# A fusion kernel at the start of its attention heads: last values by two queues, a projection moved, eight filler products, three loops written out

**Profile.** The page is one execution under the profiler, slowest core; times in us unless marked ns, Lnnn a source line. Parts: engine busy times, 40 slices in busy tenths (PEclk is TensorE's granted clock), DMA queues, the critical chain, the costliest instruction groups (busy, mean ns, idle before and its releaser), DMA issues.

```text
span 687.1 us, 17422 instructions
## 1 busy us (share of the span) xinstructions
PE 616.9 (90%) x5097; PEld 421.6 (61%) x5098; DVE 391.2 (57%) x1428; ACT 387.9 (56%) x744; POOL 279.6 (41%) x328
## 2 busy tenths in 40 slices
PE   5988899888988999999999999889999999999970
PEld 5776685667663222222222223669999999999970
DVE  0446867776574155555555653755666666666650
ACT  0223438443446999999999997334444444444430
POOL 3122333222333135555555544522455444444551
PEclk9999999999998999999999999979999999999995
DMA  8989999900024645555555244399899999989934
GB/s 314 422 262 338 330 332 319 317 12 1 12 80 90 176 108 164 145 156 152 149 153 152 62 72 135 132 283 264 241 239 246 242 246 243 244 233 246 242 50 80
DMA packets 75555, 132.00 MB, mean 192 GB/s; under 512 B 34219, under 2 KB 60252, under 8 KB 74236
## 3 DMA queue, kind: packets, MB, share of 16 engines
q1 hardware_dynamic: 60156, 114.56, 54.3%
q0 software_dynamic: 11712, 14.19, 11.2%
q10 hardware_dynamic: 3648, 2.75, 1.2%
HBM read 105.53 MB, written 58.42 MB: 239 GB/s over the span
## 4 chain that ended last, share of the span: by engine, by line
PE 64%; ACT 14%; DVE 8%; issue 6%; POOL 3%; another core or an unknown queue 2%; DMA 1%; ACTq 0%; POOLq 0%; DVEq 0%; SPq 0%
PE ps L1082 13%; PE ps L1111 9%; PE ps L944 9%; PE ps L1092 7%; PE ps L931 7%; ACT mid L1274 6%; ACT big L1274 4%; PE ps L754 2%; PE ps L763 2%; ACT big L1209 2%; DVE mid L1400 1%; POOL rstd L552 1%; PE ps L870 1%; PE ps L852 1%
## 5 line engine op out<-in xcount | busy, mean ns | idle before, releaser
L1274 ACT ACTIVATE mid<-ps 128x1536 f32<-128x1536 f32 x108 | 152.0, 1458 | 15.3 <-PE ps L931 14.0
L931 PE MATMUL ps<-mid 52*128 52x512 f16 x432 | 87.1, 391 | 14.2 <-ACT mid L1274 8.6
L1082 PE MATMUL ps<-big 128*128 128x128 f32 x756 | 98.5, 280 | 0.7 <-DVE big L1709 0.5
L1082 PEld LDWEIGHTS ps<-big 128*128 128x128 f32 x756 | 91.4, 193 | 4.9 <-issue 1.0
L694 POOL DMA_INDIRECT out<-big,mid x34 | 53.3, 1569 | 99.6 <-ACT mid L1319 72.1
L944 PE MATMUL ps<-mid 128*32 128x384 f32 x864 | 85.9, 500 | 0.4 <-issue 0.4
L1310 ACT ACTIVATE big<-big 128x384 f32<-128x384 f32 x63 | 33.1, 525 | 89.0 <-DVE big L1726 76.8
L1726 DVE TENSOR_SCALAR big<-ps,big 128x128 f32<-128x128 f32 x183 | 53.0, 346 | 38.9 <-issue 33.2
L1111 PE MATMUL ps<-big 128*128 x378 | 69.0, 331 | 2.2 <-issue 1.8
L931 PEld LDWEIGHTS ps<-mid 52*128 52x128 f16 x432 | 16.5, 94 | 77.3 <-ACT mid L1274 51.6
L1111 PEld LDWEIGHTS ps<-big 128*128 128x128 f32 x378 | 61.4, 192 | 4.0 <-issue 3.9
(11 more groups left out here) (283 smaller groups left out, 1062.1 us busy)
## 6 DMA issues: line engine op xcount, KB each, us to landing
big<-w_cat SPq DMA_DIRECT2D x63, 576.0 KB
expert_in<-expert_in SPq DMA_DIRECT2D x16, 1774.5 KB, 46.6
big<-expert_in SPq DMA_DIRECT2D x63, 136.5 KB
w_cat<-w_a SPq DMA_DIRECT2D x4, 1536.0 KB, 8.0
big<-w SPq DMA_DIRECT2D x2, 2304.0 KB, 8.4
big<-patches SPq DMA_DIRECT2D x8, 512.0 KB, 9.1
big<-patches SPq DMA_DIRECT2D x2, 2048.0 KB, 22.9
w_cat<-w_b SPq DMA_DIRECT2D x2, 1536.0 KB, 7.7
```

What stands on the lines that cost most here:

```text
L931: last = nc.tensor.matmul(SETS[kb % 2][:, c * 512:(c + 1) * 512], keysT[n_par][row:row + STK, kb * P:(kb + 1) * P], qrysT[n_par][row:row + ...
L1082: last = nc.tensor.matmul(banks[half][:, c * P:(c + 1) * P], w1_t[q][:, half * FF + c * P:half * FF + (c + 1) * P], xtT[r][:, 0:P], start= ...
L1274: nc.scalar.activation(probs[kb % 4], SETS[kb % 2], ACT.Exp, scale=0.5).then_inc(probs_ready, 1)
```

**Starting point.**

- time, median of 3: 690.88 us (687.67 to 691.99)
- profiled execution: its own time: 688.86 us
- profiled execution: its span: 687.1 us
- TensorE products busy: 616.9 us, 90% of the span
- ScalarE busy: 387.9 us, 56% of the span
- mean granted TensorE clock: 0.973 of full
- first exponential of head 0 starts: at 209.56 us
- TensorE idle ahead of the third block's scores: 1.11 us, at 211.06 us
- query projection inside head 0: 211.59 to about 213.6 us
- last attention output copied by ScalarE: at 431.42 us

**Computes.**

```python
q = hs @ Wq.T + bq
v = hs @ Wv.T + bv
q = jnp.swapaxes(q.reshape(s, b, NH, HD), 0, 1).reshape(NH, BN, HD)
q = q / jnp.maximum(jnp.linalg.norm(q, axis=2, keepdims=True), 1e-12)
...
AB = jnp.einsum('hnd,hmd->hnm', q, q)
AA = jnp.sum(q * q, axis=-1, keepdims=True)
sim = -(AA - 2.0 * AB + jnp.swapaxes(AA, -1, -2)) * HD ** (-0.5)
attn = jax.nn.softmax(sim, axis=-1)
out = jnp.einsum('hnm,hmd->hnd', attn, jnp.swapaxes(v, 0, 1))
```

**Patch.**

- The values of the last image are two row tiles. ScalarE's queue writes only the first, and SyncE's queue writes the second under a semaphore of its own. The read back waits for both.
- `query_rows` of the last image goes ahead of head 0's loop, right behind the second block's scores.
- Eight products of identity by identity (128x128 float32, into bank 6, which the first real product overwrites) are added: three ahead of the first block's scores, two at the old place of the projection, three ahead of the first product with values.
- The loops over heads on TensorE, ScalarE, VectorE and GpSimd become Python loops, so each head's instructions stand in the program by themselves, and the semaphore values in them are constants.

```diff
+WARM = (3, 2, 3)
...
             values_in(NB - 2, v_pair_out[0], 1)
+            values_out(tiles[1:], acts, v_pair_out[2])
+            sp.wait_ge(v_pair_out[2], 16)
             values_in(NB - 1, v_pair_out[1], 1)
...
+            def keep_busy(count):
+
+                for _ in range(count):
+                    nc.tensor.matmul(oacc[:, 0:P], ident[:], ident[:], start=True, stop=True)
...
                     ahead(kb + 2)
                     if first:
-                        if kb == 0:
-                            pe.wait_ge(tr_taken, 1)
-                            query_rows(NB - 1, half_of[late_tiles])
+                        if kb == 0: keep_busy(WARM[1])
...
                     ahead(kb + 3)
-                    if first and kb == 0:
-                        pe.wait_ge(pq2_taken, 1)
+                    if first and kb == 0: keep_busy(WARM[2])
                     weighted(n, par, kb)
...
+            pe.wait_ge(pq2_taken, 1)
+            keep_busy(WARM[0])
             pe.wait_ge(stack0_act, 2)
             pe.wait_ge(stack0_dve, 1)
             scores(0, 0, None)
             pe.wait_ge(act_taken, TOK_ACT)
             pe.wait_ge(stack0_dve, 3)
             scores(0, 1, None)
+            pe.wait_ge(tr_taken, 1)
+            query_rows(NB - 1, half_of[late_tiles])
             pe_head(0, 0)
             pe.wait_ge(pq3_taken, 1)
             pe_head(1, 1, old=False)
-            with pe.Fori(0, 4) as i:
+            for i in range(4):
                 for p in (0, 1):
                     pe_head(i * 2 + (2 + p), p)
...
-                    act.dma_start(v_dram.rearrange("(t p) c -> p t c", p=P)[:, rows_of[0]:rows_of[1] + 1, :],
-                                  pair).then_inc(v_pair_out[k], 16)
+                    own = 2 - k
+                    act.dma_start(v_dram.rearrange("(t p) c -> p t c", p=P)[:, rows_of[0]:rows_of[0] + own, :],
+                                  pair[:, 0:own, :]).then_inc(v_pair_out[k], 16)
...
             act_head(0)
-            with act.Fori(1, NT) as i:
+            for i in range(1, NT):
                 act_head(i)
```

More of the change, by code:

```diff
@@ L308, in fusion_kernel @@
         b2_in, x_copied = sem("b2_in"), sem("x_copied")
-        b1_in, v_pair_out = sem("b1_in"), [sem("v_pair_out0"), sem("v_pair_out1")]
+        b1_in, v_pair_out = sem("b1_in"), [sem(f"v_pair_out{k}") for k in range(3)]
         w1_in, w1_joined = [sem(f"w1_in{q}") for q in range(NW)], sem("w1_joined")
@@ L665, in _ @@
             before = step.n
-            with pool.Fori(0, 4) as i:
+            for i in range(4):
                 for p in (0, 1):
@@ L1743, in _ @@
             before = step.n
-            with dve.Fori(0, 4) as i:
+            for i in range(4):
                 for p in (0, 1):
```

**Effect.** The edit hardly moved the run time (-0.46%).

The kernel with the change takes 685.52 us (median of 8, 683.86 to 687.09) against 688.73 us before (median of 8, 686.34 to 691.99). The ratio is 0.9954, with a 95% interval of 0.9932 to 0.9975: about 3.2 us faster. A later comparison of the same two kernels gave 683.03 against 689.3 us, a ratio of 0.9913 (0.9878 to 0.9947), about 6 us. The change makes the kernel faster; by how much is known less well than the first interval alone would suggest. The change writes out four loops, one each on TensorE, ScalarE, VectorE and GpSimd, and not three as the title has it.

The account below looks back on a forecast made before the run. The prediction took TensorE and ScalarE to take turns in the heads, with TensorE late at the start of head 0. Its sum of -2.4 us took 690.88 to 688.5 us; it predicted 688.4 us, range 683.5 to 691.8.

Parts of the forecast that it names:

- TensorE is late at the start of head 0, because of the projection and the half clock.: Start of head 0: ScalarE idles 1.00 us before the fourth exponential and 2.73 before the fifth; clock 0.50.
- The start is worth 2.4 us.: Head 0: fifth exponential starts at about 216.5, not 218.88, taking 2.4 us off; the fourth's 1.00 us is contained.
- The written-out loops bring nothing.: Loops over heads: no gain found; head 9 inside TensorE's loop took 17.99 us, head 10 outside it 18.06.
- It keeps through the later heads.: Heads after head 0: coupled to its start without slack, they should keep the 2.4 us gain.
- Straight code makes engines wait for instructions.: Rival, while weights stream in: 0.8 us in each of eight heads, 6.4 us more, less 2.4; time 694.9 us.
- The sum.: Whole kernel: -2.4 us, so 690.88 becomes 688.5 us; 688.4 us was predicted.

**Why the prediction was right in its total and wrong in a step.**

The main cause of the measured gain of 3.2 us, and the largest part that is shown, is the start of head 0, where TensorE is no longer late and no longer at half clock: from the first exponential to the first output copy the kernel takes 21.17 us instead of 22.99 (-1.8 us), and 20.87 in a second trace of the same code. The written-out loops are the second part. Of them 0.5 us is shown, in head 3, and belongs to the loops of VectorE and GpSimd. Three of the seven heads behind it are short in both traces of the change (17.3 to 17.5 us instead of 17.9), about 1.5 us together; what makes them short is open. From the third to the eleventh output copy the trace with the change takes 141.27 us and the trace before 144.62, but 1.1 us of this 3.35 belong to that one trace before: with the front changed and all loops kept the stretch took 143.51 us, and with the old front and only one or two loops written out 142.80 to 143.90. Start and heads together are 5.2 us in the traces compared, of which 3.0 us arrive at the end (span 684.1 against 687.1 us); the second trace of the change has a span of 680.4 us, 6.7 us below.

- *TensorE is late at the start of head 0, because of the projection and the half clock.* Right. After the change the fourth exponential follows at once, the clock is 1.00 and the first sixteen products with values take 1.50 us, not 2.79. With the eight filler products taken out again the fourth exponential still followed at once, but the clock fell to 0.50 while TensorE waited for the values, the products took 2.45 us and the start 22.23 us: of the 1.8 us the filler brings 1.1 and the moved projection, with the split write, the rest. This rests on the traces; in time the change without the filler (ratio 0.9955) can't be told from the whole change (0.9954).
- *The start is worth 2.4 us.* The size was off: 1.8 us in this trace, 1.95 and 2.1 us in two others with the same front. Part of the miss is in the sum itself. Its terms were 0.3 us for products with values that start sooner, 1.3 for their speed and 0.5 for the next scores. That is 2.1 us and not 2.4, and it puts the fifth exponential at 216.8 and not 216.5. Speed and scores were nearly right: from the start of the products to the fifth exponential it took 3.79 us before and 2.07 with the change, 1.7 us less where 1.8 were forecast. The 0.3 us of an earlier start did not come in this trace: TensorE began the products with values 5.53 us after the first exponential before (215.09 less 209.56) and 5.53 us after it with the change (216.57 less 211.04), now waiting 1.06 us for GpSimd's copy, which waits for the DMA. In the two other traces with the filler it began 5.2 and 5.3 us after it, as forecast (5.2), and still the start gained only 2.1 and 1.95 us. The split write brought nothing that the traces show. SyncE issued the read back of these values 1.4 to 1.7 us after the first exponential in the six kernels with one write and 1.6 to 1.7 us after it in the four traces with two. The split write wasn't run by itself.
- *The written-out loops bring nothing.* Wrong, and the largest miss. With all four loops written out and nothing else changed, the kernel ran 2.6 us faster (ratio 0.9962, 0.9934 to 0.9989) and the stretch took 141.06 us. The argument compared head 9, inside TensorE's loop (17.99 us), with head 10, outside it (18.06 us). That pair could not show it: head 10 took 17.66 to 17.92 us with all loops written out too, while head 3 and some of the heads between became shorter. The engines whose loops matter were not the two of which the prediction spoke: TensorE's loop alone written out gave 143.34 us, ScalarE's alone 143.43, both 143.90, against 143.51 with all kept. VectorE's and GpSimd's written out took head 3 from 18.33 to 17.84 us and the stretch to 142.80. The Trainium skill, "Runtime: NRT & Kernel Launch", section "Instruction fetch mechanics", states that a taken branch out of the pages at hand stalls an engine until the target is fetched. A delay at TensorE's loop edge does show here: ScalarE waits about 0.4 us for scores right behind it, and no longer does with that loop written out. Whether it is a fetch isn't shown, and it costs nothing, as the next wait in the same head grows from 0.16 to 0.75 us.
- *It keeps through the later heads.* Right: with only the front changed the start took 21.04 us, the next two heads 33.85 us as in every trace, the last head and the rest 276.15 us (276.08 before), and the kernel was 3.1 us faster (ratio 0.9955, 0.9932 to 0.9977).
- *Straight code makes engines wait for instructions.* The rival didn't come. More instruction packets are fetched (29 and 21 against 22 and 17), and no head is longer. The 0.8 us a head at which it was priced came from no row.
- *The sum.* A gain of 2.4 us was forecast and 3.2 us were measured, but the two agree partly by luck: the gain in the heads was missed, and 2.2 us were lost in the traces compared where the change does nothing. Half clock between 196 and 200 us put 1.1 us ahead of the heads (the other 0.4 us were there from 29 us on), and the half clock that had been in the last head lay behind it, at 428 to 432 us. In the second trace of the same code both dips were absent; the parts ahead of the heads and behind them are 3.6 of the 3.7 us by which it is shorter. The level was off as well: the forecast of 688.4 us started from a median of three runs, 690.88 us, where eight gave 688.73. The Trainium skill, "TensorE: Matmul & The Clock Gate", section "What's actually happening", states that the number of slow products differs from run to run for one kernel. The two traces of the change agree: one has half clock at 196 to 200 us and the other none.

What stays open: why the short heads come and go. They are three of the seven behind head 3 in both traces of the whole change and four in the one with the loops alone, and none in the trace without filler, whose loops are written out as well. The trace with only VectorE's and GpSimd's loops written out has two (17.54 and 17.65 us), beside a long one of 18.36. In the traces with all loops written out, long and short heads differ in one place: about 4 us after the output copy ScalarE waits 0.6 to 0.8 us for scores in a long head and 0.2 to 0.35 in a short one. And the start and the loops each measured alone came to 3.1 and 2.6 us, but together to 3.2 us in one comparison and 6 us in the other. With only TensorE's and ScalarE's loops written out the time fell by as much as with all four (ratio 0.9964), and no stretch of its trace says why. So the times confirm that the change and its two halves are faster, and don't settle how the gain is shared; that rests on one trace of each kernel, two of the whole change.

**What to carry to other kernels.**

Price a loop by all engines that it holds, and by more than one of its iterations: head 10 was as long with the loops written out as with them, and head 3 was not. A delay at a loop's edge costs nothing if a later wait takes it in (here 0.4 us, with the next wait 0.6 us longer once it was gone). Where TensorE has to wait for data and the granted clock falls meanwhile, a few products on data at hand, placed just ahead of the wait, can keep the rate of what follows (here 1.50 instead of 2.45 us for sixteen products, with no exponential later for them). And before a difference of half a per cent between two traces is explained, cut them into stretches by rows that both have, and set aside those that the change doesn't reach: between two traces of one code they differed by 3.6 us.

**What the runs showed of the hardware that was not expected.**

- TensorE's rows hid a delay. In the kernel with the change, TensorE's timeline and those of the engines behind it, in a long head:

```profile
303.48 0.60 PE L939 MATMUL ps<-mid 52*128 52x512 f16 x3
...
305.30 4.13 ACT L1284 ACTIVATE mid<-ps 128x1536 f32<-128x1536 f32 x3 [0.77 <-PE ps L939]
305.38 0.17 DVE L1652 COPY logit<-ps 128x16 f32<-128x16 f32 x1 [3.11 <-PE ps L973]
```

  and in a short one:

```profile
321.36 0.60 PE L939 MATMUL ps<-mid 52*128 52x512 f16 x3
...
322.64 4.14 ACT L1284 ACTIVATE mid<-ps 128x1536 f32<-128x1536 f32 x3 [0.22 <-PE ps L939]
322.70 0.17 DVE L1652 COPY logit<-ps 128x16 f32<-128x16 f32 x1 [2.56 <-PE ps L973]
```

  The exponential starts 1.82 us after the start of the scores in one and 1.28 us after them in the other, and VectorE's copy of the logits is late by the same half microsecond, though TensorE's rows are spaced alike up to there. The Trainium skill, "Perfetto Trace Analysis", section "Tensor Engine Instruction (MATMUL, LD_WEIGHTS)", states that the end of a product is estimated from its size and not observed. This fits: the two engines that wait show the delay, TensorE's own rows don't. What the delay is isn't shown.
- The half clock moves. Ahead of the heads all ten kernels run the same code up to 200 us. There it was between 196 and 200 us in two traces, one of the whole change and one with the loops alone, and not in the second trace of the whole change. In four others it was between 44 and 52 us (clock 0.62 to 0.95 over four microseconds) and cost 1.4 to 1.6 us by 60 us. The first exponential came between 209.45 and 212.30 us, in no order that the changes explain.
